# Edge records formed on VectorE instead of GpSimd, and the last flags stored ahead of the record copies

## The chip, the cores and the metric

The program runs on one core of one Trainium2 chip. A core has five engines with queues of their own: TensorE (PE), VectorE (DVE), ScalarE (ACT), GpSimd (POOL) and SyncE (SP, which here only issues transfers); 16 DMA engines move data between the device memory and the on-chip memory of 128 partitions. The metric is device time in microseconds (us), the median of several runs. A line such as L595 is line 595 of the kernel before.

## The reference

Four graph layers run one after another over 100,000 nodes of 128 numbers and 25,000 edges. Each layer adds to x what its edges bring; cut to the skeleton:

```python
edge_index = jnp.stack([src, dst])
h = relu(layernorm(x)); x = x + L0(h, src, dst, edge_weight)      # weighted sum of messages
h = relu(layernorm(x)); x = x + L1(h, edge_index, ...)            # attention, softmax over dst
h = relu(layernorm(x)); x = x + L2(h, edge_index, ...)            # hypergraph
h = relu(layernorm(x)); x = x + L3(h, ..., src, dst, edge_attr_4, edge_attr_8, ...)
```

L0 gathers the rows h[dst], scales them by the edge's weight and sums them by src. L1 sums by dst, L2 first by clipped dst and then by src, L3 by dst. A sum by some key is done on edges sorted by this key, with flags that tell where a run of equal keys goes on. The edges come in sorted by dst.

## The kernel before

The kernel has eight stages with a barrier of all five engines between them (`stage_end`). The change lies in stage 1 alone, which prepares tables; stages 2 to 8 gather rows of nodes edge by edge in 49 groups of 512 edges, compute on them, and add results back with indirect transfers. Stage 2 begins with POOL's gathers of node rows for L0.

In stage 1 two things go on at once. The *dense part* copies x to the output table, adds a bias row to each node (`dense_chunk`, sum in L398) and appends four columns. x comes in 71 chunks of 11 rows per partition through five buffers; SP issues loads and stores, and keeps at most a few chunks ahead. POOL adds the biases to the first 25 chunks, DVE to the other 46 (`dense_rest`). The *edge part* works in this order:

- ACT issues the loads of src, dst, the shifted dst, the weights and the edge attributes (L985 to L999), 97 full rows of 256 edges and one short row each. The semaphore `ids_in` counts the first three arrays, `raw_in` the weights and attributes.
- DVE checks that dst is sorted (L1279 to L1282) and leaves a flag. All engines that need it load it to choose a branch; here the edges are sorted.
- POOL interleaves src, dst, weight and attributes into records of 16 numbers (L594 to L600, `rec_st`). ACT stores these to `rec_raw` (L1001) and loads them back in edge order (L1017).
- DVE sorts the src keys by a bitonic network of exchange steps (`sort`, L1301 and L1302; the sign words come from `gray`, L1285). In step 3 it prepares weights and the bias row (`prepare_weights`, done in L1487, semaphore `biases_ready`), in step 12 the flags for dst and clipped dst. Some exchange distances go through PE transposes.
- After the sort DVE writes the order of the edges (`unpack`, L1354). ACT stores the sorted keys and loads each key's neighbours. POOL gathers the records in the new order (`gathers("BY_SRC", ...)`, 49 groups of four gathers, L567) into a ring of four buffers; ACT copies what is needed out of the ring (`keep_records`, L1008), and a group's buffer is free for a later gather when ACT has copied it (semaphore `taken`).
- DVE goes on to `dense_rest`, then computes the src flags (`run_flags`, L1374) and the targets of the sums, waits for ACT's copies, and converts two columns to integers (L1539, L1540). ACT stores the flags (`store_flags`, L1040), waits for all three flag stores, and ends the stage.

POOL's broadcast (L590) fills the table `nvh` with the last hyperedge weight; SP waits for it (`dense_ready`, L448) before it loads the other hyperedge weights and the first chunks of x.

Each engine's program is written out by hand, and each waits at semaphores at the places where `wait_ge` stands in it. On DVE, `link` makes an instruction wait for the one before it to have finished.

Of the kernel before, what the change touches and what calls it, by code (L numbers as in the profile page):

```python
# [29 lines left out]
P = 128  # L30
# [12 lines left out]
REC = 16  # L43
R_SRC, R_DST, R_W, R_LAST, R_A4, R_A8 = 0, 1, 2, 3, 4, 8
# [7 lines left out]
PER_LANE = N // P  # L52
# [66 lines left out]
class Order:  # L119
# [13 lines left out]
    def link(self, ins):  # L133
        self.need(self.done(ins))


def for_groups(eng, body, order=None):


    for g in range(UNROLL):  # L140
        start = order.off if order else 0
        body(group(g))
        steady = order.off - start if order else 0
    first = order.off if order else 0
    with eng.Fori(1, NG // UNROLL) as i:
        if order:
            order.base = i * (UNROLL * steady) - UNROLL * steady
            order.off = first
        for place in range(UNROLL):
            body(Group(i, place))  # L150
        if order:
            assert order.off == first + UNROLL * steady, (order.off, first, steady)
    if order:
        order.base, order.off = 0, first + (NG // UNROLL - 1) * UNROLL * steady
    assert NG % UNROLL == 1
    body(group(NG - 1))


def build_gnn(nc, x, src, dst, edge_attr_4, edge_attr_8, edge_weight, node_vec1, node_vec1_n2,
# [15 lines left out]
    with ctx:  # L175
# [3 lines left out]
        def sem(name):  # L179
            return ctx.enter_context(nc.semaphore(name))  # L180
# [41 lines left out]
        rec_st = big[:, 0:4096]  # L222
        src_i, dst_i = big[:, 4096:4352].bitcast(i32), big[:, 4352:4608].bitcast(i32)
        wt_in, at4_in, at8_in = big[:, 4608:4864], big[:, 4864:5888], big[:, 5888:7936]
# [10 lines left out]
        nv1, nv2, nvh = (big[:, NV + k * PER_LANE:NV + (k + 1) * PER_LANE] for k in range(3))  # L235
# [4 lines left out]
        hw_last = wv_st[:, 95:96]  # L240
# [21 lines left out]
        pads_ready, raw_in, rec_ready, raw_stored = sem("pads_ready"), sem("raw_in"), sem("rec_ready"), sem("raw_stored")  # L262
        dvec_in, dense_ready = sem("dense_vectors_in"), sem("dense_consts")
# [12 lines left out]
        ids_in = sem("ids_in")  # L276
# [7 lines left out]
        def of_rows(name):  # L284
            return recs_in if name == "BY_DST" else rows_in
# [82 lines left out]
        def cols4(tile, G, width=4):  # L368
            return tile[:, bass.ds(G.g * width, width)] if not isinstance(G.g, int) else tile[:, G.g * width:(G.g + 1) * width]
# [168 lines left out]
        def _(pool):  # L538
            g_ = nc.gpsimd
# [46 lines left out]
                for g in range(NG):  # L586
                    body(group(g))

            pool.wait_ge(dvec_in, 48)
            g_.tensor_copy(nvh, hw_last.broadcast_to([P, PER_LANE])).then_inc(dense_ready, 1)  # L590

            pool.wait_ge(ids_in, 16 * 6)
            pool.wait_ge(raw_in, 16 * 6)
            r16 = rec_st.rearrange("p (f c) -> p f c", c=REC)  # L594
            g_.tensor_copy(r16[:, :, R_SRC], src_i)  # L595
            g_.tensor_copy(r16[:, :, R_DST], dst_i)
            g_.tensor_copy(r16[:, :, R_W], wt_in)
            g_.memset(r16[:, :, R_LAST], 0.0)
            g_.tensor_copy(r16[:, :, R_A4:R_A4 + 4], at4_in.rearrange("p (f c) -> p f c", c=4))
            g_.tensor_copy(r16[:, :, R_A8:R_A8 + 8], at8_in.rearrange("p (f c) -> p f c", c=8)).then_inc(rec_ready, 1)  # L600

            pool.wait_ge(raw_stored, 16)
            unsorted = load_unsorted(pool)
            with pool.If(unsorted > 0):
# [374 lines left out]
        def _(act):  # L979
# [25 lines left out]
            def keep_records(name, to, n):  # L1005
                def body(G):
                    of_rows(name).wait(act, name, G)
                    S_.copy(cols4(to, G, 4 * n).rearrange("p (t c) -> p t c", c=n),  # L1008
                           rows_r[G.place][:, 0:4 * REC].rearrange("p (t c) -> p t c", c=REC)[:, :, 0:n]
                           ).then_inc(R["taken"], 1)  # L1010
                for_groups(act, body)
# [10 lines left out]
            def exchange_keys(which, n_keys, n_done):  # L1022

                act.wait_ge(keys_ready, n_keys)
                k = keys_dram[which]
                act.dma_start(k[1:EP + 1].rearrange("(q f) -> q f", f=F), keyl).then_inc(keys_stored, 16)
                act.dma_start(k[0:1].unsqueeze(0), edge_mark[0:1, 0:1]).then_inc(keys_stored, 16)
                act.dma_start(k[EP + 1:EP + 2].unsqueeze(0), edge_mark[0:1, 1:2]).then_inc(keys_stored, 16)
                act.wait_ge(keys_stored, 48 * n_done)

            def neighbours(which, n):
                k = keys_dram[which]
                act.dma_start(prevl, k[0:EP].rearrange("(q f) -> q f", f=F)).then_inc(keys_in, 16)
                act.dma_start(nextl, k[2:EP + 2].rearrange("(q f) -> q f", f=F)).then_inc(keys_in, 16)
                act.wait_ge(keys_in, 32 * n)

            def store_flags(which, n):

                act.wait_ge(flags_ready, n)
                act.dma_start(flags_dram[which].rearrange("(q f) -> q f", f=F), same[which]).then_inc(flags_stored, 16)  # L1040
# [8 lines left out]
            act.wait_ge(recs_stored, 16)  # L1049
            exchange_keys("src", 3, 2)  # L1050
            neighbours("src", 2)
            keep_records("BY_SRC", rec_s, 4)
            act.wait_ge(R["taken"], 2 * NG)
            store_flags("src", 3)
            act.wait_ge(flags_stored, 48)
            stage_end(act, 1)

# [197 lines left out]
        def _(dve):  # L1255
            V = nc.vector
            order = Order(dve, vec)
            link, done, need = order.link, order.done, order.need
# [22 lines left out]
            ask(V.tensor_reduce(worst, tmp_f, AX.X, ALU.max))  # L1281
            V.tensor_reduce(steps_down[:, :], bank[1][0:1, 0:P], AX.X, ALU.max).then_inc(flag_ready, 1)  # L1282


            link(V.tensor_scalar(gray, pos[:, :], 1, None, ALU.logical_shift_right))  # L1285
            link(V.tensor_tensor(gray, gray, pos[:, :], ALU.bitwise_xor))
# [567 lines left out]
```

## Time and profile before

| | |
|---|---|
| median of 3 runs | 3593.74 us (3589.24 to 3598.01) |
| the profiled execution's own time | 3593.74 us |
| its span | 3591.9 us, 33806 instructions |
| busy share of the span | PE 51%, DVE 42%, ACT 27%, POOL 74% |
| stage 1, up to stage 2's first gather | 508.89 us |

The page gives the busy time of each engine, and the busy share in 40 equal slices of some 90 us. The first five or six slices are stage 1:

```profile
span 3591.9 us, 33806 instructions
## 1 busy us (share of the span) xinstructions
PE 1832.7 (51%) x7735; PEld 1375.6 (38%) x7735; DVE 1493.1 (42%) x4375; ACT 969.3 (27%) x2608; POOL 2675.4 (74%) x2284
## 2 busy tenths in 40 slices
...
DVE  6874315555101444445333257722222216997000
...
POOL 0767777778887777770888877778888887778887
```

A digit is a tenth of the slice. POOL is idle in the first slice and busy from the second on; DVE is busy in the first four, and nearly idle in the sixth. The share is an average over stages with different limits: which engine sets the end of stage 1 is read from the timeline, where each row gives the start, the duration, the engine and line, the operation, output and input, and in brackets how long the engine had idled before it and what ended that.

### The profile page before, as it was taken

The page shows a single profiled execution, that of the slowest core. Times are in us where ns is not written, and L with a number is a line of the kernel's source. Part 1 is how long each engine was busy: PE and PEld are TensorE (multiplying, and loading weights), DVE is VectorE, ACT ScalarE, POOL GpSimd, SP SyncE. Part 2 cuts the span into 40 slices and gives each one's busy share as a digit, 9 for nine tenths or more (in the row PEclk, how much of TensorE's full clock was granted, in tenths as well). Part 3 has the DMA queues.
Part 4 walks back from the last instruction along what each step waited for, and adds up shares of the span by engine and source line. Part 5 has one row for each costly group of instructions (what it writes and reads, how often), then busy time and mean ns, then how long its engine had stood idle before and what let it go on. Part 6 is the DMA issues. An engine that isn't in the chain of part 4 may idle for free.

```text
span 3591.9 us, 33806 instructions
## 1 busy us (share of the span) xinstructions
PE 1832.7 (51%) x7735; PEld 1375.6 (38%) x7735; DVE 1493.1 (42%) x4375; ACT 969.3 (27%) x2608; POOL 2675.4 (74%) x2284
## 2 busy tenths in 40 slices
PE   0000017777201899994999623376666656775000
PEld 0000005555101777773776423343433335665000
DVE  6874315555101444445333257722222216997000
ACT  0000014444101455551111135532222224554000
POOL 0767777778887777770888877778888887778887
PEclk9999997767555555555555555555555557998555
DMA  2999813345443222220555456655555555667443
GB/s 85 286 294 333 285 38 86 86 74 68 37 36 44 53 54 54 54 54 22 75 73 72 48 120 156 156 117 103 103 103 103 104 93 155 177 172 119 37 36 34
DMA packets 380201, 377.04 MB, mean 105 GB/s; under 512 B 76369, under 2 KB 307635, under 8 KB 379823
## 3 DMA queue, kind: packets, MB, share of 16 engines
q0 software_dynamic: 156800, 133.81, 28.1%
q1 hardware_dynamic: 182834, 209.37, 18.4%
q10 hardware_dynamic: 40512, 33.32, 3.8%
q14 instruction: 43, 0.35, 0.0%
q8 instruction: 12, 0.20, 0.0%
HBM read 227.20 MB, written 149.12 MB: 105 GB/s over the span
## 4 chain that ended last, share of the span: by engine, by line
POOL 36%; issue 10%; PE 4%; DMA 2%; DVE 1%; ACT 0%; ACTq 0%; POOLq 0%; DVEq 0%; SPq 0%
POOL out_dram L581 21%; POOL work L567 10%; POOL big L567 5%; PE bank L849 1%; PE bank L848 1%; DMA out_dram<-work,idx_add_d 1%; PE bank L745 1%; DMA out_dram<-big,idx_add_d 0%; ACT work L1069 0%; DVE work L1679 0%; DVE work L1414 0%; DMA work<-out_dram,idx_src_d 0%; DVE work L1571 0%; PE bank L904 0%; DVE work L1419 0%
## 5 line engine op out<-in xcount | busy, mean ns | idle before, releaser
L1571 DVE TENSOR_TENSOR_SCAN work<-work,bank 128x512 f32<-128x512 f32 (+1 forms) x343 | 426.5, 1265 | 396.1 <-PE bank L745 227.5
L567 POOL DMA_INDIRECT work<-out_dram,idx_src_d x392 | 374.8, 956 | 124.1 <-issue 118.9
L581 POOL DMA_INDIRECT out_dram<-work,idx_add_d x196 | 308.5, 1574 | 152.2 <-ACT work L1147 93.3
L1069 ACT ACTIVATE work<-work 128x128 f32<-128x128 f32 x784 | 317.4, 481 | 322.3 <-DVE work L1566 223.6
L581 POOL DMA_INDIRECT out_dram<-work,idx_add_s x196 | 312.6, 1595 | 60.6 <-issue 59.1
L745 PE MATMUL bank<-ident,work 128*128 128x128 f32 x588 | 160.7, 429 | 382.4 <-ACT work L1069 199.8
L581 POOL DMA_INDIRECT out_dram<-big,idx_add_s x196 | 305.7, 1560 | 62.2 <-issue 54.0
L581 POOL DMA_INDIRECT out_dram<-big,idx_add_d x196 | 304.6, 1554 | 62.1 <-issue 55.2
L567 POOL DMA_INDIRECT work<-rec_d,idx_e_s x196 | 216.3, 1103 | 80.5 <-issue 58.5
L745 PEld LDWEIGHTS bank<-ident,work 128*128 128x128 f32 x588 | 113.1, 221 | 424.9 <-issue 154.4
L567 POOL DMA_INDIRECT work<-he,idx_last_s x196 | 192.9, 984 | 75.5 <-issue 59.4
L567 POOL DMA_INDIRECT big<-out_dram,idx_dst_s x196 | 187.8, 958 | 63.0 <-issue 59.1
L788 PE MATMUL bank<-ident,work 128*128 128x128 f32 x392 | 96.3, 427 | 268.9 <-ACT work L1069 268.7
L567 POOL DMA_INDIRECT big<-out_dram,idx_src_d x196 | 185.1, 944 | 62.0 <-issue 59.4
L567 POOL DMA_INDIRECT work<-out_dram,idx_dst_d x196 | 184.9, 943 | 59.7 <-issue 59.7
L1637 DVE TENSOR_TENSOR work<-work,w_K 128x1024 f32<-128x1024 f32 x49 | 60.3, 1231 | 330.0 <-DMA work<-out_dram,idx_dst_d 330.0
L1062 ACT ACTIVATE work<-work,eps_col 128x4 f32<-128x4 f32 (+1 forms) x196 | 58.4, 298 | 493.6 <-DVE work L1547 488.3
L756 PE MATMUL bank<-work 128*128 128x128 f32 x392 | 89.9, 402 | 185.8 <-ACT work L1069 114.7
L788 PEld LDWEIGHTS bank<-ident,work 128*128 128x128 f32 x392 | 77.2, 224 | 273.2 <-issue 231.2
L1771 DVE TENSOR_TENSOR big<-work,rec 128x128 f32<-128x128 f32 x196 | 70.4, 421 | 261.6 <-ACT work L1218 261.6
L1557 DVE BATCH_NORM_STATS2 work<-work 128x6 f32<-128x128 f32 x784 | 165.7, 279 | 1.7
L848 PE MATMUL bank<-negc,one 1*128 1x128 f32 x392 | 155.2, 497 | 16.1 <-DVE work L1702 16.1
(284 smaller groups left out, 4411.3 us busy)
## 6 DMA issues: line engine op xcount, KB each, us to landing
out_dram<-big SPq DMA_DIRECT2D x71, 726.0 KB, 8.2
big<-in_x_dram SPq DMA_DIRECT2D x71, 704.0 KB, 7.0
work<-flags_src SPq DMA_DIRECT2D x98, 256.0 KB, 3.8
work<-flags_dst SPq DMA_DIRECT2D x98, 256.0 KB, 3.5
edge_w<-big SPq DMA_DIRECT2D x49, 512.0 KB, 3.3
work<-edge_w ACTq DMA_DIRECT2D x49, 512.0 KB
work<-flags_clip SPq DMA_DIRECT2D x49, 256.0 KB, 4.4
he<-work SPq DMA_DIRECT2D x49, 256.0 KB, 2.5
```

The costliest lines, as they stand in the source:

```text
L567: g_.indirect_dma_start(to, None, table_ap, bass.IndirectOffsetOnAxis(ap=f[:, at_:at_ + 1], axis=0)).then_inc(of_rows(name).of(G), 16)
L581: g_.indirect_dma_start(table[:, :], bass.IndirectOffsetOnAxis(ap=of[:, at_:at_ + 1], axis=0), row, None, compute_op=ALU.add).then_inc(add ...
L745: last = T.transpose(out[:, t * P:(t + 1) * P], of[:, t * P:(t + 1) * P], ident[:, :])
L756: T.matmul(bank[G.slot][:, c], h_r[G.slot][:, c], diag_r[G.slot][:, c], start=True, stop=True)
L788: last = T.transpose(bank[2 * G.slot + t // 4][:, t % 4 * P:(t % 4 + 1) * P], h8[G.slot][:, t * P:(t + 1) * P], ident[:, :])
L848: T.matmul(o, one[0:1, :], negc1[0:1, :], start=True, stop=False)
L1062: S_.activation(s[:, 104:104 + tiles], s[:, 81:81 + 2 * tiles:2], ACT.Sqrt, bias=eps_col[:, :]).then_inc(S["dev"], 1)
L1069: last = S_.activation(h[:, t * P:(t + 1) * P], v(t), ACT.Relu, bias=stat[:, 8 + t:9 + t], scale=stat[:, t:t + 1])
L1557: done(V.bn_stats(s[:, 16 + 6 * t:22 + 6 * t], v(t)))
L1571: return V.tensor_tensor_scan(to, flag_r[G.place][rows, :], of, before if G.from_(1) else 0.0, ALU.mult, ALU.add)
L1637: done(V.tensor_tensor(t4(v8[G.slot]), r[:, :, 0:D], over(wts["K1"][:, :], W8), ALU.subtract))
L1771: return V.tensor_tensor(to[:, :, k_to:k_to + n, :], w_.broadcast_to([P, GROUP, n, MUL]), y[:, :, R_A4 + y_:R_A4 + y_ + n].unsqueeze(3).br ...
```

## The change

Two edits. The broadcast to `nvh` and the six operations that form the records move from POOL's program into DVE's, behind the check that dst is sorted and ahead of `gray` and the sort. The operations are the same; each now waits for the one before it. In ACT's program the store of the src flags, with its wait for them, moves from behind the loop that copies the gathered records to a place ahead of it.

```diff
--- before.py
+++ after.py
@@ -586,19 +586,6 @@
                 for g in range(NG):
                     body(group(g))
 
-            pool.wait_ge(dvec_in, 48)
-            g_.tensor_copy(nvh, hw_last.broadcast_to([P, PER_LANE])).then_inc(dense_ready, 1)
-
-            pool.wait_ge(ids_in, 16 * 6)
-            pool.wait_ge(raw_in, 16 * 6)
-            r16 = rec_st.rearrange("p (f c) -> p f c", c=REC)
-            g_.tensor_copy(r16[:, :, R_SRC], src_i)
-            g_.tensor_copy(r16[:, :, R_DST], dst_i)
-            g_.tensor_copy(r16[:, :, R_W], wt_in)
-            g_.memset(r16[:, :, R_LAST], 0.0)
-            g_.tensor_copy(r16[:, :, R_A4:R_A4 + 4], at4_in.rearrange("p (f c) -> p f c", c=4))
-            g_.tensor_copy(r16[:, :, R_A8:R_A8 + 8], at8_in.rearrange("p (f c) -> p f c", c=8)).then_inc(rec_ready, 1)
-
             pool.wait_ge(raw_stored, 16)
             unsorted = load_unsorted(pool)
             with pool.If(unsorted > 0):
@@ -1049,9 +1036,9 @@
             act.wait_ge(recs_stored, 16)
             exchange_keys("src", 3, 2)
             neighbours("src", 2)
+            store_flags("src", 3)
             keep_records("BY_SRC", rec_s, 4)
             act.wait_ge(R["taken"], 2 * NG)
-            store_flags("src", 3)
             act.wait_ge(flags_stored, 48)
             stage_end(act, 1)
 
@@ -1281,6 +1268,19 @@
             ask(V.tensor_reduce(worst, tmp_f, AX.X, ALU.max))
             V.tensor_reduce(steps_down[:, :], bank[1][0:1, 0:P], AX.X, ALU.max).then_inc(flag_ready, 1)
 
+
+            dve.wait_ge(dvec_in, 48)
+            V.tensor_copy(nvh, hw_last.broadcast_to([P, PER_LANE])).then_inc(dense_ready, 1)
+
+
+            dve.wait_ge(raw_in, 16 * 6)
+            r16 = rec_st.rearrange("p (f c) -> p f c", c=REC)
+            link(V.tensor_copy(r16[:, :, R_SRC], src_i))
+            link(V.tensor_copy(r16[:, :, R_DST], dst_i))
+            link(V.tensor_copy(r16[:, :, R_W], wt_in))
+            link(V.memset(r16[:, :, R_LAST], 0.0))
+            link(V.tensor_copy(r16[:, :, R_A4:R_A4 + 4], at4_in.rearrange("p (f c) -> p f c", c=4)))
+            V.tensor_copy(r16[:, :, R_A8:R_A8 + 8], at8_in.rearrange("p (f c) -> p f c", c=8)).then_inc(rec_ready, 1)
 
             link(V.tensor_scalar(gray, pos[:, :], 1, None, ALU.logical_shift_right))
             link(V.tensor_tensor(gray, gray, pos[:, :], ALU.bitwise_xor))
```

In DVE's program, at the place behind the check of dst (`wv_st` holds the last hyperedge weight, `big` the edge arrays and records). Before:

```order
L1282 TENSOR_REDUCE steps_down<-bank 1x1 [waits pe_answered]
L1285 TENSOR_SCALAR big<-pos 128x256
L1286 TENSOR_TENSOR big<-big,pos 128x256 [waits vec_order]
L290 TENSOR_LOAD steps_down [waits flag_ready,vec_order]
L290 ISA x2
```

and in the changed kernel, whose lines are numbered anew, so that L1282 is another instruction there:

```order
L1269 TENSOR_REDUCE steps_down<-bank 1x1 [waits pe_answered]
L1273 COPY big<-wv_st 128x781 [waits dense_vectors_in]
L1278 CAST big<-big 128x256 [waits raw_in]
L1279 CAST big<-big 128x256 [waits vec_order]
L1280 COPY big<-big 128x256 [waits vec_order]
L1281 MEMSET big 128x256 [waits vec_order]
L1282 COPY big<-big 128x256x4 [waits vec_order]
L1283 COPY big<-big 128x256x8 [waits vec_order]
L1285 TENSOR_SCALAR big<-pos 128x256
L1286 TENSOR_TENSOR big<-big,pos 128x256 [waits vec_order]
L290 TENSOR_LOAD steps_down [waits flag_ready,vec_order]
```

Seven instructions have come in between the check and the sort's first operation, and one of them waits for `raw_in`, the weights and edge attributes.

In ACT's program, at the end of its part of stage 1 (`keys_src` are the sorted keys in device memory, `rec_s` what is kept of the records). Before:

```order
L1033 DMA work<-keys_src 98x256 [waits keys_stored]
L1034 DMA work<-keys_src 98x256
L1008 ACT_TABLE_LOAD [waits rows_in0]
L1008 COPY rec_s<-work 128x16 [waits keys_in]
L1008 COPY rec_s<-work 128x16 [waits rows_in1]
```

and in the changed kernel:

```order
L1020 DMA work<-keys_src 98x256 [waits keys_stored]
L1021 DMA work<-keys_src 98x256
L1027 DMA flags_src<-work 98x256 [waits flags_ready,keys_in]
L995 ACT_TABLE_LOAD
L995 COPY rec_s<-work 128x16 [waits rows_in0]
L995 COPY rec_s<-work 128x16 [waits rows_in1]
```

The store of the flags, which waits for DVE's `flags_ready`, now stands ahead of the table load and of the first copy of a group.

## Rows read from the trace of the kernel before

**Rows 1.** POOL timeline: start us, duration us, instruction, [idle before <-releaser].

```profile
229.60 1.17 POOL L567 DMA_INDIRECT work<-rec_d,idx_e_s  x1 [21.08 <-DVE idx_e_s L1354]
...
471.91 0.94 POOL L567 DMA_INDIRECT work<-rec_d,idx_e_s  x1 [0.30 <-issue]
...
504.37 0.94 POOL L567 DMA_INDIRECT work<-rec_d,idx_e_s  x1 [0.31 <-issue]
508.89 0.94 POOL L567 DMA_INDIRECT big<-out_dram,idx_dst_s  x1 [3.58 <-ACTq L281]
```

**Rows 2.** ACT and its DMA queue, timeline.

```profile
108.88 0.56 ACTq L1026 DMA_DIRECT2D keys_dst<-work  x1
...
241.43 1.28 ACT L1008 ACT_TABLE_LOAD   x1 [149.65 <-DMA work<-rec_d,idx_e_s]
...
506.61 0.20 ACT L1008 COPY rec_s<-work 128x16 f32<-128x16 f32 x1 [4.54 <-DMA work<-rec_d,idx_e_s]
506.84 0.35 ACTq L1040 DMA_DIRECT2D flags_src<-work  x1
```

**Rows 3.** DVE timeline, end of stage 1.

```profile
507.28 0.33 DVE L1540 CAST idx_last_s<-rec_s 128x196 int32<-128x196 f32 x1
```

**Rows 4.** DVE timeline, start.

```profile
3.42 1.76 DVE L1273 MEMSET big<- 128x2048 f32 x1 [0.38 <-issue]
...
22.76 0.28 DVE L1282 TENSOR_REDUCE steps_down<-bank 1x1 int32<-1x128 f32 x1 [0.77 <-PE bank L684]
22.97 0.27 DVE L1285 TENSOR_SCALAR big<-pos 128x256 int32<-128x256 int32 x1
...
27.95 0.29 DVE L1453 COPY work<-big 98x256 f32<-98x256 f32 x1 [4.25 <-issue]
...
48.82 0.29 DVE L1487 TENSOR_TENSOR w_C<-w_C,w_K 128x128 f32<-128x128 f32 x1
```

**Rows 5.** POOL timeline, edge records and first dense chunk.

```profile
78.75 0.75 POOL L595 CAST big<-big 128x256 f32<-128x256 int32 x1 [69.47 <-DMA big<-in_edge_attr_dram]
...
81.99 1.95 POOL L600 COPY big<-big 128x2048 f32<-128x2048 f32 x1
94.45 0.28 POOL L610 MEMSET big<- 128x11 f32 x5 [10.50 <-issue]
...
95.61 3.14 POOL L398 TENSOR_TENSOR big<-big,w_C 128x1408 f32<-128x1408 f32 x1
```

**Rows 6.** Issues of edge and x loads: start us, duration us, instruction.

```profile
19.24 0.31 ACTq L997 DMA_DIRECT2D big<-in_edge_attr_dram  x1
...
19.50 43.46 SPq L457 DMA_DIRECT2D big<-in_x_dram  x4
```

**Rows 7.** Windows: stretch, length, busy PE PEld DVE ACT POOL, PEclk, DMA, GB/s.

```profile
42.00:61.00 19.00, 2.39 (x10) 1.86 (x10) 14.97 (x63) 0.00 (x0) 0.00 (x0) 1.00 0.07 26
```

**Rows 8.** DVE timeline, sort steps beside POOL's work.

```profile
82.12 1.97 DVE L1302 TENSOR_TENSOR big<-big 128x128 f32<-128x128 f32 x1
...
84.33 0.29 DVE L1302 TENSOR_TENSOR big<-big 128x128 f32<-128x128 f32 x1
...
95.63 3.28 DVE L1301 TENSOR_TENSOR big<-big 128x128 f32<-128x128 f32 x1
```

**Rows 9.** POOL's dense sums: ns min/median/max, first to last start, forms.

```profile
L398 POOL TENSOR_TENSOR big<-big,w_C x25: 3144/3190/3525, 95.6 to 205.3; 128x1408 f32<-128x1408 f32 x25
```

**Rows 10.** DVE timeline, dense rest and flags.

```profile
231.24 0.18 DVE L395 COPY big<-big 128x11 f32 x1 [0.38 <-DVE work L1361]
...
241.22 0.18 DVE L395 COPY big<-big 128x11 f32 x1 [2.76 <-DMA big<-in_x_dram]
...
426.28 0.18 DVE L395 COPY big<-big 128x11 f32<-128x11 f32 x1 [2.08 <-DMA big<-in_x_dram]
...
435.02 0.41 DVE L1374 TENSOR_TENSOR work<-work 98x256 f32<-98x256 f32 x1
```

**Rows 11.** DVE groups, 230 to 434 us: count, busy, mean ns, idle before.

```profile
L395 DVE COPY big<-big 128x11 f32 x45 | 8.5, 189 | 105.6 <-DMA big<-in_x_dram 105.2 <-DVE work L1361 0.4
```

## The prediction

> **What bounds the kernel now.** Both edits lie in the first stage, so after the page's busy shares I read timelines of that stage, engine by engine, backwards from its end. Stage 2 begins with POOL's gather at 508.89 [rows 1]; all five engines meet at the barrier ahead of it and nothing of the change lies behind it, so what moves this point moves the end. Ahead of it stands one long run of POOL: 196 indirect gathers of sorted records, from 229.60 to 504.37, 1.41 us apart on average (274.77 over 195 steps) and 1.25 where nothing runs beside them (26 steps in 32.46 us, 471.91 to 504.37). ACT's last copy of their records starts at 506.61, the store of the flags is issued at 506.84 [rows 2], and DVE's last conversion ends at 507.61 [rows 3]. The first gather waited 21.08 us for DVE, which was sorting. DVE, from 22.97 on [rows 4], has no wait of more than a microsecond until the sort is done, except the 4.25 us in which it fetches a flag. So DVE's sort and then POOL's gathers set the stage. Beside the gathers DVE does the other dense chunks, from 231.24, and computes the flags at 435.02 [rows 10]. This work is hidden: DVE then idles until the last copy.
>
> **The profile and the runs.** The profiled execution took 3593.74 us, also the median of the runs shown; 1.84 us of it lie outside its span of 3591.9. The sum is made against 3593.74.
>
> **The copies that move to DVE.** POOL loses a broadcast and six record operations. The six ran from 78.75 to 83.94, after it had waited 69.47 us for the edge attributes [rows 5]; POOL had nothing else to do. On DVE they stand ahead of L1285, which began at 22.97 [rows 4]. Behind the new wait is queued everything DVE does: the sort, the weights, the flags, the dense rest. PE, ACT and, through the biases, POOL wait for it.
>
> When do the attributes land? At 78.75 before. They are 97 rows of 4 KB and 97 of 8 KB (1.19 MB), issued from 19.24 on [rows 6]. While they alone are moving, the 16 DMA engines are 0.07 busy and move 26 GB/s [rows 7]: about one engine's work. At 26 GB/s, 1.19 MB take 45.8 us and would land at 65.1; the other 13.7 us I put down to the x loads that share the way, from 19.50 on. The broadcast now comes behind L1282, which ends at 23.04, and SP's x loads come behind the broadcast, so they start near 24.5, 5 us later. Pro rata 5 of 59.5 us give back 1.2; the bounds are 0 and 13.7.
>
> The Trainium skill, "DMA: Bandwidth & Descriptors", section "Why a DMA increments its semaphore by 16 and not by 1", says that a transfer is split over the largest number of DMA engines, up to 16, that divides its outer sizes. By that rule 97 rows go to one engine; the trace agrees (26 GB/s, 0.07 busy). Had the copy been spread over all 16, the landing would come early and the delay below would mostly vanish, which is the second rival's other form; the rule speaks against it.
>
> The six on DVE: 256 columns take 0.27 [rows 4], and four of the six are of that size, some strided: 0.29 each, 1.2. For 2048 columns the rows have a fill of 1.76 on DVE and POOL's copy of 1.95; I take 1.76, and half of it for 1024. With 0.2 for six handovers that is 4.0. With copies at twice the fill's speed it is 2.7, with everything half as slow again 6.0. The broadcast, under 1.76, lies within the wait.
>
> L1285 so starts at 78.75 - 1.2 + 4.0 = 81.55, 58.6 later. Off this goes a stall that POOL's copies caused: the step at 82.12 took 1.97 instead of 0.29 [rows 8], with three small ones 2.4 in all. **DVE's shift: 56.2.**
>
> POOL's dense sums do the same to the sort: beside them a step takes 3.28 [rows 8]. There are 25, from 95.6 to 205.3 [rows 9], all inside the sort, each worth up to 3.0. POOL's dense work waits for the biases, which were done at 49.11 [rows 4] and now are at 107.7; its first sum began at 95.61 [rows 5] and now can near 108.5. So the sums run from there to about 221, and the sort now ends near 285: all 25 still lie inside. I take no change; 0.2 per sum either way gives 5.
>
> The dense rest starts when the sort ends and keeps its own pace, set by x: 41 steps from 241.22 to 426.28 are 4.51 us each [rows 10], and DVE idles 105.2 us for x [rows 11]. POOL's own sums, with no gathers beside them, came at 4.57 (24 steps in 109.7). So taking the gathers away gains about nothing; I keep 0, with 8 us (0.2 a step) as the bound. The flags, ready at 435.43, come at 491.6.
>
> **The store that moves ahead of the copies.** Queued behind its wait on ACT are a table load and all 49 copies of gathered records. POOL's ring holds four groups, 16 gathers; the fifth group waits for ACT's first copy. Before, that copy came at 242.7, right behind the table load of 1.28 [rows 2], so the ring hardly ever stopped POOL. Now POOL issues 16 gathers near 286 to 306 and stops until the flags are there: about 187 us of idle. From 491.6: 0.35 to issue the store, 1.28 for the table, 0.20 for a copy, 0.4 of handovers, so POOL goes on at 493.8. The 180 gathers left are 179 steps of 1.2485, 223.5: the last starts at 717.3 instead of 504.37, **212.9 later**. The cover of the flags' work is gone: sort, dense rest and nine tenths of the gathers stand in one row.
>
> The tail gets shorter. From the last gather to stage 2 were 4.52 us, the flags' landing being the last thing; it has now long landed, and DVE's conversion is late next: 507.61 and some 0.3 of barrier, 1.0 sooner.
>
> **Sum.** 212.9 - 1.0 = 211.9; 3593.74 + 211.9 = 3805.6, so 3806.
>
> **Rivals.**
> *The gathers aren't held.* The store sits in ACT's DMA queue, and the copies go on beside it. Then POOL's run only moves with the sort: 56.2 - 1.0, 3649. Against it: the first keys were ready at 28.24 (L1453, [rows 4]) yet ACT issued their store at 108.88 [rows 2], because it stood at an earlier wait. A wait ahead of a DMA holds up ACT.
>
> *DVE's delay is made good.* For it: during the new wait DVE is idle, and if POOL's 25 sums fell there, the sort would lose no 25 stalls of about 2.65, 66 us: 3740. Against it: the biases come out of DVE behind that wait. The other form is that the attributes land near 24 (58.6 shrinks to some 5): 3752. Against that stand the 78.75 of [rows 5] and the 26 GB/s of [rows 7].
>
> *Waits don't hold what stands behind them* (not slower). If an instruction that waits lets later ones pass on its own engine, neither edit costs anything: the sort starts at 22.97 as before, the gathers run at once. Then 2.4 of stalls and 1.0 of tail go, up to 4.0 of copies come in: 3594. It decides wherever work that needs nothing of the awaited thing starts early. Against it: POOL's fills at 94.45 needed no edge record and still started only after the 69.47 us of waiting [rows 5].
> The Trainium skill, "PSUM — Partial Sum Buffer", section "Engine vs sequencer instructions", calls the queues of ScalarE, VectorE and GpSimd strictly first in, first out; by that rule this rival is out, and the trace agrees at that place.
>
> **How the numbers follow.** Forecast 3806: 0.86. Gathers not held, 3649: 0.05. Delay made good, 3740 to 3752: 0.05. Not slower, 3594: 0.03. Something else: 0.01. Around the forecast: landing -12.5 to +1.2, copies -1.3 to +2.0, sums 5 either way, dense rest -8 to 0, and the runs' own spread of 4.5 (3589.24 to 3598.01). Not all come together, so the range is 3782 to 3819. It leaves out the rivals (0.13) and some 0.05 of the forecast's tails. Less than 0.2% (7 us) can't be told from no change: faster 0.01, same 0.03, slower 0.96.
>
> **What would show it.** In the changed profile: DVE idle some 54 us ahead of the first record conversion, which starts near 77.5; six record operations of about 4.0 in all; the weights' last bias near 107.7; the first gather near 286; exactly 16 gathers, then about 187 us of POOL idle that ends with ACT's first copy; ACT idle until the flags at about 491.6; gathers 1.25 apart; stage 2 from about 721, and from there the spacing of before. A first gather before 270 or after 295 makes the DVE part wrong; gathers that run through make the second part wrong; a stage 2 that lasts longer or shorter than before makes the step wrong that nothing behind the barrier changes.

## The result and the profile after

The changed kernel took 3812.64 us (median of 4 runs, 3812.34 to 3817.58); the kernel before, run beside it, 3595.88 us (4 runs, 3589.24 to 3599.51). The ratio is 1.0608 (1.0590 to 1.0627): 217 us slower, where 212 were forecast. 3812.64 lies in the range of 3782 to 3819.

The profiled execution took 3815.57 us. Its page, the span, busy time and two rows of slices (each digit a tenth of a slice of some 95 us):

```profile
span 3813.2 us, 33804 instructions
PE 1827.8 (48%) x7735; PEld 1370.3 (36%) x7735; DVE 1499.0 (39%) x4382; ACT 967.9 (25%) x2608; POOL 2642.2 (69%) x2277
...
DVE  1985410155550034444443325762122223998000
...
POOL 0721057777888877777268887767888887778887
```

The busy times hardly moved: DVE has 6 us more, POOL 33 less. The 221 us are idle time, and the slices show where. DVE's first slice falls from 6 to 1, and POOL, which was busy from the second slice on, has a hole of two slices (the digits 1 and 0) in the middle of stage 1.

The DVE timeline of after, from the check of dst to the end of stage 1 (start us, duration us, instruction, in brackets the idle time before it and what ended it):

```profile
22.90 0.28 DVE L1269 TENSOR_REDUCE steps_down<-bank 1x1 int32<-1x128 f32 x1 [0.77 <-PE bank L671]
23.10 0.55 DVE L1273 COPY big<-wv_st 128x781 f32<-128x781 f32 x1
77.91 0.38 DVE L1278 CAST big<-big 128x256 f32<-128x256 int32 x1 [54.26 <-DMA big<-in_edge_attr_dram]
...
79.71 0.69 DVE L1282 COPY big<-big 128x1024 f32<-128x1024 f32 x1
80.44 1.23 DVE L1283 COPY big<-big 128x2048 f32<-128x2048 f32 x1
81.58 0.29 DVE L1285 TENSOR_SCALAR big<-pos 128x256 int32<-128x256 int32 x1
81.90 0.43 DVE L1286 TENSOR_TENSOR big<-big,pos 128x256 int32<-128x256 int32 x1
89.69 0.29 DVE L1453 COPY work<-big 98x256 f32<-98x256 f32 x1 [7.36 <-issue]
...
292.25 0.26 DVE L1354 TENSOR_SCALAR idx_e_s<-big 128x196 int32<-128x196 int32 x1
...
498.25 0.41 DVE L1374 TENSOR_TENSOR work<-work 98x256 f32<-98x256 f32 x1
...
727.46 0.33 DVE L1540 CAST idx_last_s<-rec_s 128x196 int32<-128x196 f32 x1
```

L1285 stood at 22.97 [rows 4] and stands at 81.58, behind a wait of 54.26 us for the edge attributes. The flag fetch ahead of L1453 takes 7.36 us instead of 4.25. L1374, the flags, ends at 498.66 instead of 435.43 [rows 10].

ACT and its DMA queue in after:

```profile
498.74 0.34 ACTq L1027 DMA_DIRECT2D flags_src<-work  x1
499.11 1.28 ACT L995 ACT_TABLE_LOAD   x1 [409.61 <-DVE work L1374]
500.41 0.52 ACT L995 COPY rec_s<-work 128x16 f32<-128x16 f32 x4
```

POOL in after, the gathers of the sorted records and the first gather of stage 2 (the rows that answer to [rows 1]):

```profile
293.42 1.17 POOL L567 DMA_INDIRECT work<-rec_d,idx_e_s  x1 [80.30 <-DVE idx_e_s L1354]
...
315.62 0.94 POOL L567 DMA_INDIRECT work<-rec_d,idx_e_s  x1 [0.30 <-issue]
500.88 1.16 POOL L567 DMA_INDIRECT work<-rec_d,idx_e_s  x1 [184.31 <-ACT rec_s L995]
...
724.51 0.94 POOL L567 DMA_INDIRECT work<-rec_d,idx_e_s  x1 [0.30 <-issue]
728.12 0.94 POOL L567 DMA_INDIRECT big<-out_dram,idx_dst_s  x1 [2.67 <-DVEq L281]
```

The row at 315.62 is the 16th gather. ACT had idled 409.61 us ahead of its table load; behind the first of its copies (the row shows four in one) POOL goes on, after 184.31 us. Read together: the gathers moved 63.8 us with the sort (229.60 to 293.42), then stand for 184.31, then run at 1.249 us each (223.63 over 179 steps). Stage 2 begins at 728.12 instead of 508.89, 219.2 later, and from there to the end of the span it takes 3085.1 us (3083.0 before). So the whole loss lies ahead of stage 2.

### The profile page after: what moved, and what is told of

Its sections match the earlier page's. It is cut to its first block, busy times and chain, and to the rows that moved or that the text cites. A ratio compares the mean times of both kernels' runs of the same rounds, so it can differ in the third digit from the quotient of the medians.

```text
span 3813.2 us, 33804 instructions
## 1 busy us (share of the span) xinstructions
PE 1827.8 (48%) x7735; PEld 1370.3 (36%) x7735; DVE 1499.0 (39%) x4382; ACT 967.9 (25%) x2608; POOL 2642.2 (69%) x2277
## 4 chain that ended last, share of the span: by engine, by line
POOL 34%; issue 9%; PE 4%; DMA 2%; DVE 1%; ACT 0%; POOLq 0%; ACTq 0%; DVEq 0%; SPq 0%
POOL out_dram L581 20%; POOL work L567 9%; POOL big L567 5%; DMA out_dram<-work,idx_add_d 1%; PE bank L836 1%; PE bank L835 1%; PE bank L732 1%; PE bank L891 0%; DMA out_dram<-big,idx_add_d 0%; PE bank L898 0%; PE bank L879 0%; DVE work L1679 0%; DVE work L1414 0%; PE bank L886 0%; DVE work L1571 0%
## 5 line engine op out<-in xcount | busy, mean ns | idle before, releaser
L567 POOL DMA_INDIRECT work<-rec_d,idx_e_s x196 | 188.6, 962 | 323.7 <-ACT rec_s L995 184.3
L743 PEld LDWEIGHTS bank<-work 128*128 128x128 f32 x392 | 76.9, 292 | 345.3 <-issue 345.3
```

Source lines behind the costliest of these rows:

```text
L567: g_.indirect_dma_start(to, None, table_ap, bass.IndirectOffsetOnAxis(ap=f[:, at_:at_ + 1], axis=0)).then_inc(of_rows(name).of(G), 16)
L743: T.matmul(bank[G.slot][:, c], h_r[G.slot][:, c], diag_r[G.slot][:, c], start=True, stop=True)
```

## The experiments

The theory: edit 1 (the copies) puts the landing of the attributes ahead of the sort; edit 2 (the store) puts the end of the flags' work ahead of nine tenths of the gathers. Rivals that were tested: that only one of the two costs the time, that the copies cost as instructions and not by their wait, that the store costs wherever it stands, that POOL's sums beside the sort are not what slows it. The kernel before, on the same chip, took 3596.92 (19 runs, 3590.32 to 3605.2) beside the first four experiments and 3598.91 (7 runs, 3589.6 to 3602.7) beside the last four.

**One edit at a time.** Edit 1 alone takes the changed kernel and puts the store back:

```diff
-            store_flags("src", 3)
             keep_records("BY_SRC", rec_s, 4)
             act.wait_ge(R["taken"], 2 * NG)
+            store_flags("src", 3)
```

> The first edit alone: the record operations on DVE, the flags' store at its old place. Theory A (DVE stands at the wait for the edge attributes and everything behind it moves by what the changed kernel showed, 63.8 us at the sort's end, while gathers and dense rest still run side by side): first gather near 293, stage 2 near 573, 3660 us (64 more than before). Rival B (the delay of the sort is covered by slack somewhere and only shows together with the second edit): under 3620 us, with the first gather still near 293.

Measured: 3662.97 us (3661.51 to 3664.01), ratio 1.0180 (1.0163 to 1.0197), 66.0 above before. Its POOL timeline:

```profile
296.03 1.17 POOL L567 DMA_INDIRECT work<-rec_d,idx_e_s  x1 [83.03 <-DVE idx_e_s L1354]
...
572.42 0.94 POOL L567 DMA_INDIRECT work<-rec_d,idx_e_s  x1 [0.30 <-issue]
576.93 0.94 POOL L567 DMA_INDIRECT big<-out_dram,idx_dst_s  x1 [3.57 <-ACTq L281]
```

The gathers start 66.4 later than in before, run through in 276.4 us (274.77 before), and stage 2 comes 68.0 later. DVE's wait is 54.74 us here.

Edit 2 alone is the reverse of that diff on the kernel before:

```diff
+            store_flags("src", 3)
             keep_records("BY_SRC", rec_s, 4)
             act.wait_ge(R["taken"], 2 * NG)
-            store_flags("src", 3)
```

> The second edit alone: the flags' store ahead of the copies on ACT, the record operations on POOL. Theory A (ACT stands at the store's wait, the ring of four groups fills, POOL stops after 16 gathers until the flags are ready near 435.4): POOL idle of some 185 us ending near 437.7, 180 gathers 1.25 us apart, last near 661, stage 2 near 665, 3752 us (156 more than before). Rival B (the hold matters only behind a late sort): under 3620 us. If A is right in both, the two edits add: 64 + 156 = 220 against the 217 of the changed kernel.

Measured: 3750.27 us (3745.37 to 3751.69), ratio 1.0421 (1.0403 to 1.0438), 153.4 above before. POOL again:

```profile
436.81 1.16 POOL L567 DMA_INDIRECT work<-rec_d,idx_e_s  x1 [182.46 <-ACT rec_s L1008]
...
664.04 0.94 POOL L567 DMA_INDIRECT big<-out_dram,idx_dst_s  x1 [2.59 <-DVEq L281]
```

The stop of 182 us is there without the copies, and ends 2.2 us after the flags (L1374 ends at 434.59). The two edits cost 66.0 and 153.4, in sum 219.4, against 216.8 for both: they add, as two pieces of one chain should. That either alone costs everything is out.

**Is it the copies, or where they wait?** Edit 1 with the copies put into the ninth step of the sort, where the attributes have landed. (This kernel forms the records in the branch for sorted edges alone.)

```diff
-            dve.wait_ge(raw_in, 16 * 6)
-            r16 = rec_st.rearrange("p (f c) -> p f c", c=REC)
-            ...
+            def form_records():
+                dve.wait_ge(raw_in, 16 * 6)
+                ...
             def meanwhile(k):
 
+                if k == 9:
+                    form_records()
```

> The first edit alone, but the six record operations stand inside DVE's sort, behind its step 9, where the attributes have landed (the order is meant for sorted edges alone). Theory A (what costs is the wait and what is queued behind it, not the 3.7 us of operations): no wait at them, the sort ends 1 to 4 us later than before, 3596 to 3602 us. Rival C (the operations are dear on DVE, or POOL's sums and DVE's sort now meet in a worse way): 3610 us or more. The time in which DVE fetches the flag should be back at 4.3 us from 7.4 if the store of the records beside it made it longer.

Measured: 3599.17 us (10 runs, 3594.28 to 3600.97), ratio 1.0005 (0.9996 to 1.0015). The same instructions cost nothing that can be measured. The DVE timeline of this kernel shows the flag fetch, and the six operations without a wait ahead of the first:

```profile
30.38 0.30 DVE L1445 COPY work<-big 98x256 f32<-98x256 f32 x1 [6.54 <-issue]
...
82.30 0.38 DVE L1493 CAST big<-big 128x256 f32<-128x256 int32 x1
...
84.83 1.23 DVE L1498 COPY big<-big 128x2048 f32<-128x2048 f32 x1
```

The six take 3.7 us on DVE, 82.30 to about 86, and yet the sort, at 198.08 us with them inside, is no longer than before's 198.47. Some 2.4 us of that are the stalls that POOL's copies no longer cause. The other 1.7 come of where POOL's sums happen to fall: they cost the sort 63.9 us here and 65.6 in before, by the account at the end of this section. The expected flag fetch of 4.3 was missed: it took 6.54, although the records' store comes only long behind it here.

**Is the landing late because of the 97 rows?** Edit 1, with each load of 97 rows cut into 96 and 1:

```diff
-            act.dma_start(wt_in[0:full, :], edge_weight[0:full * F].rearrange("(q f) -> q f", f=F)).then_inc(raw_in, 16)
+            act.dma_start(wt_in[0:96, :], edge_weight[0:96 * F].rearrange("(q f) -> q f", f=F)).then_inc(raw_in, 16)
+            act.dma_start(wt_in[96:97, :], edge_weight[96 * F:97 * F].rearrange("(q f) -> q f", f=F)).then_inc(raw_in, 16)
...
-            dve.wait_ge(raw_in, 16 * 6)
+            dve.wait_ge(raw_in, 16 * 9)
```

> The first edit alone, with each edge array's load of 97 rows cut into 96 rows and 1 row. Theory A (97 rows go through about one DMA engine, so 1.19 MB need over 45 us; 96 rows spread over all): the attributes land before 30, DVE's wait for them shrinks from 54 us to under 8, the sort ends within 5 us of before, 3590 to 3602 us. Rival D (the landing is set by the x loads and the shared bandwidth): the landing stays behind 60 and the time above 3640 us.

Measured: 3604.08 us (10 runs, 3599.78 to 3609.58), ratio 1.0018 (1.0008 to 1.0027). Its DVE timeline:

```profile
17.92 0.40 DVE L1282 CAST big<-big 128x256 f32<-128x256 int32 x1 [6.25 <-DMA big<-in_edge_attr_dram]
...
30.99 0.29 DVE L1457 COPY work<-big 98x256 f32<-98x256 f32 x1 [8.60 <-issue]
```

and its window while the loads move (stretch, length, busy PE PEld DVE ACT POOL, PEclk, DMA share, GB/s):

```profile
10.00:18.00 8.00, 0.58 (x2) 0.11 (x2) 0.98 (x4) 0.00 (x0) 0.00 (x0) 1.00 0.70 170
```

The attributes land at 17.92 instead of 77.91, at a share of 0.70 and 170 GB/s instead of 0.07 and 26 [rows 7]. The wait of 54 us is a property of the 97-row loads, and with it goes nearly all of edit 1's cost. The Trainium skill, "DMA: Bandwidth & Descriptors", section "Why a DMA increments its semaphore by 16 and not by 1", has a transfer split over the largest number of DMA engines that divides its outer sizes: 16 for 96 rows, one for 97. Both windows agree.

The median is 2 us over the upper end that was expected. Its first gather came at 237.21, 7.6 later than before's: 4.35 more in the flag fetch (8.60 us) and 4.6 more in the sort (203.04 us), less 1.3 by which the sort's sign words began earlier (21.65 instead of 22.97). Fetch and sort are taken up below.

**Does the store cost because it is early, or because it stands in ACT's row?** The changed kernel, with the store issued by SP at the end of SP's own work in stage 1, so that ACT waits for nothing between the neighbours and the copies:

```diff
-            store_flags("src", 3)
             keep_records("BY_SRC", rec_s, 4)
...
+            sp.wait_ge(flags_ready, 3)
+            sp.dma_start(flags_dram["src"].rearrange("(q f) -> q f", f=F), same["src"]).then_inc(flags_stored, 16)
             stage_end(sp, 1)
```

> The changed kernel, but the early store of the src flags and its wait stand in SP's program, behind the dense stores, instead of in ACT's. Theory A (POOL's gathers are held because ACT stands at a wait ahead of the copies that free the ring; the early store itself costs nothing): no idle of POOL among the gathers, as with the first edit alone, and the flags' landing no longer last: 1 us less than that, 3662 us. Rival E (storing the flags early, among the gathers, is itself what costs): 3700 us or more.

Measured: 3661.49 us (3653.72 to 3663.77), ratio 1.0183 (1.0163 to 1.0203), what edit 1 alone costs. POOL:

```profile
564.99 0.94 POOL L569 DMA_INDIRECT work<-rec_d,idx_e_s  x1 [0.30 <-issue]
568.62 0.94 POOL L569 DMA_INDIRECT big<-out_dram,idx_dst_s  x1 [2.68 <-DVEq L281]
```

So it is not the early store that costs 150 us but the wait ahead of it, with all copies behind it on one engine. What an early store gives is the tail: 3.63 us from the last gather to stage 2 instead of 4.52.

**What do POOL's sums cost the sort?** The kernel before with 10 of the dense chunks on POOL instead of 25, the others with DVE's rest:

```diff
-POOL_STEPS = 5
+POOL_STEPS = 2
```

> The kernel before, with 10 of the 25 dense chunks of POOL left to it and 15 more done by DVE behind the sort. Theory A (each of POOL's sums beside the sort stops DVE for about 2.65 us, and the dense rest is hidden beside the gathers): the sort ends near 189, 40 us sooner; 15 more chunks beside the gathers slow these by 0.68 us each (274.8 - 195 x 1.2485 = 31.3 over 46 chunks), so stage 2 begins near 479, 30 us sooner: 3567 us. Rival F (the sums cost the sort little, or DVE's rest becomes the end): 3590 us or more, with the last gather waiting on nothing and the flags later than the last copy.

Measured: 3568.70 us (3567.68 to 3569.48), ratio 0.9923 (0.9904 to 0.9942), 30.2 faster than before. POOL's group of sums (ns min/median/max, first to last start) and then its timeline:

```profile
L398 POOL TENSOR_TENSOR big<-big,w_C x10: 3145/3190/3323, 94.7 to 135.7; 128x1408 f32<-128x1408 f32 x10
```

```profile
193.04 1.17 POOL L567 DMA_INDIRECT work<-rec_d,idx_e_s  x1 [54.04 <-DVE idx_e_s L1354]
...
476.69 0.94 POOL L567 DMA_INDIRECT work<-rec_d,idx_e_s  x1 [0.30 <-issue]
481.16 0.94 POOL L567 DMA_INDIRECT big<-out_dram,idx_dst_s  x1 [3.52 <-ACTq L281]
```

The sort takes 161.01 us instead of 198.47. Fifteen sums fewer give back 37.5, 2.50 each. The gathers take 283.65 us instead of 274.77, since more of the dense work now lies beside them (0.59 for each of the 15 chunks). The sort ended 36.6 us sooner, not 40: a sum cost 2.50 and not 2.65, and the flag fetch took 5.46 us here.

**A kernel faster than both.** The kernel before with the 96-and-1 loads, 10 chunks on POOL and the store on SP; the records stay on POOL. Its edits are those shown above.

> A kernel for speed, from the one before: loads of 96 rows and 1 row, 10 dense chunks on POOL, the early flags' store on SP; the records stay on POOL. Theory A: edge ids land near 9 instead of 21, so the sort starts some 12 us sooner; with the 40 us of the sums the first gather comes near 178, the last near 463, stage 2 near 467: 42 us less than before, 3554 us. Rival F (dense chunks now end last, 61 of them at 4.5 us behind the sort): stage 2 waits for the flags' landing, 3565 us or more.

Measured: 3566.57 us (3555.2 to 3568.52), ratio 0.9919 (0.9899 to 0.9939). It beats both kernels but misses the expectation of 3554 and lies where the rival there had it; it can't be told from the experiment ahead of it. The profiled execution is the one of 3555.2. In it the gathers start at 184.25, not near 178 (the flag fetch took 7.00 us), and stage 2 at 468.79, 12.4 before the 481.16 above. Stage 2 waits there for DVE's last conversion, which ended at 468.46, and not for the flags, whose store SP had issued at 462.90; so the rival's reason doesn't hold in that execution. The three other runs, 3564.63 to 3568.52, left no profile; what took 10 us back in them is open.

**What lengthens the flag fetch?** Edit 1 alone, with ACT's store of the records held until DVE has passed the fetch:

```diff
             act.wait_ge(rec_ready, 1)
+            act.wait_ge(keys_ready, 1)
             act.dma_start(rec_raw.rearrange("(q f) c -> q (f c)", f=F), rec_st[0:LANES, :]).then_inc(raw_stored, 16)
```

> The first edit alone, with the store of the records on ACT held until DVE's first key copy, so that it does not run while DVE fetches the flag and branches. Theory G (that fetch is slowed by transfers of the records beside it, 7.4 us against 4.3): 4 to 5 us from L1286's end to L1453's start. Rival H (it takes longer for another reason, such as the place in the program): 7 us or more.

Measured, in a single run: 3648.9 us. DVE at the fetch:

```profile
82.02 0.43 DVE L1287 TENSOR_TENSOR big<-big,pos 128x256 int32<-128x256 int32 x1
86.36 0.29 DVE L1454 COPY work<-big 98x256 f32<-98x256 f32 x1 [3.91 <-issue]
```

The windows of the fetch, first in the kernel with edit 1 alone, where the record store was issued at 81.67, then here:

```profile
82.40:89.60 7.20, 0.00 (x0) 0.00 (x0) 0.00 (x0) 0.02 (x1) 0.00 (x0) 1.00 0.62 224
```

```profile
82.50:86.30 3.80, 0.00 (x0) 0.00 (x0) 0.00 (x0) 0.00 (x0) 0.00 (x0) 1.00 0.01 2
```

With no data moving the fetch takes 3.91 us, just under the 4 to 5 expected; with the store beside it 7.39. So the transfers beside it lengthen it. The trace also says where the time goes. DVE's load of the flag (TENSOR_LOAD, L290) takes 0.55 us without the store and 1.48 with it. The larger part is the jump over the block for unsorted edges, from its branch to the next one: 2.85 us without the store and 5.39 with it. In each of these jumps one packet of 8 KB moves on the DMA queue for instructions. In the first of the two windows (queue, kind, packets, MB, share of 16 engines):

```profile
q10 hardware_dynamic: 112, 1.61, 62.0%
q14 instruction: 1, 0.01, 0.3%
```

It begins 1.0 us after the branch without the store and 3.6 with it, and DVE reaches the next branch 1.5 us after its end both times. So what is called the flag fetch here is mostly the time behind the jump, and the store's effect lies mostly ahead of that packet. That the packet brings DVE the instructions behind the jump is argued from its place, not shown.

How much is lost isn't set by the DMA share alone: three kernels with the same program up to there took 4.25 us (before), 4.96 (edit 2 alone) and 5.46 (10 chunks on POOL), with loads moving beside all of them. What in a transfer decides is open.

**What the sums cost in each kernel, read from the traces.** DVE's instructions from L1313 to L1354 are the same, in the same order, in the kernels below. Their spacing can therefore be set against the shortest spacing that any of these profiles shows for the same pair. What is over 0.3 us is a delayed step. Where the records are formed on POOL, the delays at 79 to 83 us come from its copies and are left out:

| kernel | sort, us | lost beside the sums, us | of them delayed by under 2.5 us |
|---|---|---|---|
| before | 198.47 | 65.6 for 25 sums | 7 |
| store alone | 198.78 | 66.0 for 25 | 7 |
| store on SP | 198.83 | 68.2 for 25 | 4 |
| record store later | 199.53 | 68.9 for 25 | 4 |
| after | 200.55 | 70.0 for 25 | 3 |
| copies alone | 203.16 | 72.1 for 25 | 1 |
| 96-row loads | 203.04 | 72.3 for 25 | 1 |
| 10 chunks on POOL | 161.01 | 27.5 for 10 | 2 |

A full delay is 2.8 to 3.0 us, a POOL sum's own 3.14 to 3.20 less the step's 0.29. What a short one is stands in the traces of after. DVE:

```profile
184.18 3.23 DVE L1302 TENSOR_TENSOR big<-big 128x128 f32<-128x128 f32 x1
...
190.24 0.43 DVE L1333 COPY big<-bank 128x256 f32<-128x256 f32 x1 [0.78 <-PE bank L653]
190.70 1.73 DVE L1301 TENSOR_TENSOR big<-big 128x128 f32<-128x128 f32 x1
```

and POOL:

```profile
184.08 3.19 POOL L398 TENSOR_TENSOR big<-big,w_C 128x1408 f32<-128x1408 f32 x1
...
188.95 3.33 POOL L398 TENSOR_TENSOR big<-big,w_C 128x1408 f32<-128x1408 f32 x1
```

The first sum began at 184.08 and DVE's next step, L1302, lasted until just behind the sum's end, 187.4 against 187.3. The second began at 188.95, shortly ahead of a wait for PE; DVE then waited 0.78 us and copied PE's result in an undelayed 0.43, and only the step behind that was held, for 1.73, until the sum ended near 192.3. A sum that falls there is partly free. In before all seven short delays stand behind such a copy from PE's bank, in after all three. In the kernels of the table all 132 exchange steps that began while a sum ran were held, and none of the 30 copies out of PE's bank that did. The sort's length follows from where the sums happen to fall.

## Why the prediction was right, and where it was not

- **The landing and the copies.** 77.55 and 4.0 us were forecast, 77.91 and 3.67 measured, so L1285 stood at 81.58 against 81.55. That these agree to 0.03 is luck: the landing came 0.36 later than forecast and the copies took 0.33 less. The piece of 2048 columns took 1.23 and not 1.76 and the one of 1024 0.69 and not 0.88; three of the four of 256 took 0.38 and not 0.29. That the wait is one of the 97-row loads, the 96-row kernel showed. How much of the 13.7 us put down to the x loads is theirs no run separates.
- **The flag fetch.** Missed. The sum took it over unchanged, at 4.25; it took 7.36, 3.1 more, and the range had no term for it. The edit puts the fetch right behind the record store, and the kernel with that store held back, in its single run, shows that this is the cause (7.39 to 3.91 us).
- **The relief of 2.4 and the sums.** Here the term was mis-sized. POOL's copies had cost the sort 2.4 in before, small delays counted, as forecast. But the 25 sums, taken as unchanged with 5 us either way, cost 70.0 instead of 65.6, so the sort came out 2.1 longer where 2.4 shorter was forecast. The bound held; the middle value did not. That the sums would all still lie inside the sort was right: they began at 111.69 to 209.97, and ended well ahead of the 221 that was forecast.
- **DVE's shift.** 56.2 forecast, 63.8 measured at L1354: 58.6 of wait and copies, 3.1 of the fetch, 2.1 of the sort. The first gather came at 293.42 and not near 286, inside the 270 to 295 that the prediction had named.
- **The dense rest.** Taken as 0 with a bound of -8; from its first copy to the flags 203.6 us instead of 204.2, so -0.6. The flags were at 498.66 and not 491.6, all of it the shift ahead.
- **The store ahead of the copies.** Exactly 16 gathers, 184.31 us of idle against about 187, POOL back 2.2 us after the flags as worked out, 223.63 for the 179 steps against 223.5. The last gather came 220.1 later, against 212.9: the 7.6 of DVE's shift less 0.6 of the dense rest, and 0.1 in the steps.
- **The tail.** -1.0 forecast, 3.61 instead of 4.52 measured, -0.9.
- **The sum.** 211.9 forecast for stage 2, 219.2 measured. Behind the barrier 2.1 more were measured where none was expected; in the profiles of the eight experiments this part takes 3080.0 to 3088.6, so it isn't told from nothing. By the medians the change costs 216.8. The misses of the flag fetch and of the sums go the same way and don't cancel, which puts the time 6 us below the upper end of the range; that the forecast came so near rests on the two waits, which were read rightly, and not on luck.

Of the rivals, that the gathers aren't held fell with POOL's idle time of 184.31 us, and that the delay is made good fell with DVE's wait of 54.26 us and with the sums that began only at 111.69. That waits let others pass fell with ACT: its table load needs nothing of the flags, and stood until they were there, 409.61 us. The store on SP shows the same from the other side, since without that wait ahead of them the copies ran and the 150 us were gone.

## What to carry to other kernels

Before a wait is put into an engine's program, list what stands behind it there and who needs that: a store of 0.34 us cost 150 us because 49 copies that freed another engine's buffers stood behind its wait, and on an engine with nothing behind it the same store cost nothing. A copy that moved to another engine cost its wait here, not its duration: the same six operations cost 66 us where their data was still on the way, and nothing that could be measured 60 us later. Where two engines slow each other, fewer operations on the one can be worth more than their own time on the other: 15 chunks taken from POOL made the stage 27.7 us shorter, although DVE had to do them.

## What the runs showed of the hardware

- A load of 97 rows moved at 26 GB/s; cut into 96 rows and one, the same data came in at 170 GB/s, and the wait for it was 6.25 us instead of 54.
- A fetch of a flag, with the branch on it, held DVE for 3.91 us with no data moving beside it and for up to 8.60 beside transfers. Loading the flag was 0.55 to 1.48 us of it; the jump behind it took 2.85 to 6.72, and one packet of 8 KB on the DMA queue for instructions ran in each.
- A POOL sum of 3.14 to 3.20 us on 128x1408 numbers delays a DVE step by nearly its whole length, 2.8 to 3.0 us. A DVE copy out of PE's bank beside such a sum was not delayed (0.43 us), so a sum that begins ahead of a wait for PE costs less: 1.4 to 2.4 us.
